# Two rows per token of the last head, fetched one by one by SyncE

## What was changed

GpSimd gathers only 14 rows of head 7; choices 0 and 1 of that head are fetched by SyncE into a buffer `side`, one transfer of 1 KB per token and choice, 256 per tile. Their table addresses (in bytes) are made from the row numbers: VectorE adds the head's offset, TensorE transposes the two columns to two rows, VectorE multiplies by the row's size, and SyncE loads 32 of them into registers at a time. `side` is single; the fetch for a tile waits until the tile before has been weighed. TensorE weighs the two rows in the last turn of head 7, ahead of that turn's own. The choice of the second four heads starts in turn 16 in place of 20, and the queries of the attention move behind it, to turns 20 and 21.

```diff
+SIDE_HEAD = H - 1
+SP_ROWS = 2
+SIDE = SP_ROWS
+SIDE_GROUPS = ((SIDE, 7), (7, 12), (12, TOPK))
+ROW_BYTES = 2 * D * 4
+LOADED = 32
...
+        side = sb("side", [P, SIDE, 2 * D])
+        side_f = sb("side_f", [P, SIDE])
+        side_at = sb("side_at", [SIDE, 2, P], U32)
+        table_bytes = table.bitcast(U8).flatten()
...
-        T_SIMS = (8, 9, 14, 15)
-        T_MORE_QUERIES = (12, 13)
-        T_KEYS = (8, 10, 16, 18)
-        T_PAIRS = (12, 20)
+        T_SIMS = (8, 9, 11, 13)
+        T_MORE_QUERIES = (20, 21)
+        T_KEYS = (8, 10, 12, 14)
+        T_PAIRS = (12, 16)
+        T_SIDE = 20
...
+        def fetch(queue, kind, t, j, q0, q1, landed):
+
+            _, picks = nc.values_load_multi_w_load_instructions(
+                side_at[j:j + 1, t.p, q0:q1], engines=(kind,), min_val=0, max_val=(H * NKEY * NKEY - 1) * ROW_BYTES,
+                skip_runtime_bounds_check_because="it is made of two keys' numbers and a head's")
+            for q in range(q0, q1):
+                queue.dma_start(side[q:q + 1, j, :].bitcast(U8),
+                                table_bytes[bass.ds(picks[q - q0], ROW_BYTES)].unsqueeze(0)).then_inc(landed, 16)
...
+            def side_rows(t):
+                sp.wait_ge(side_ready, t.n + 1)
+
+                sp.wait_ge(side_done, t.n + 1)
+                sp.sem_inc(side_go, 1)
+                for j in range(SP_ROWS):
+                    for q0 in range(0, P, LOADED):
+                        fetch(sp, mybir.EngineType.SP, t, j, q0, q0 + LOADED, sp_landed)
...
             with sp.Fori(0, TILES // 2 - 2) as i:
                 load_after(Tile(i + 1, 0))
                 store(Tile(i, 0))
+                side_rows(Tile(i + 1, 0))
                 load_after(Tile(i + 1, 1))
                 store(Tile(i, 1))
+                side_rows(Tile(i + 1, 1))
...
-                    for group, (j0, j1) in enumerate(ROW_GROUPS):
+                    for group, (j0, j1) in enumerate(pool_groups(h)):
...
+                if SIDE_HEAD // QUAD == d:
+                    V.tensor_scalar(side_f[:, :], row_f[:, SIDE_HEAD % QUAD, 0:SIDE],
+                                    float(SIDE_HEAD * NKEY * NKEY), None, ALU.add).then_inc(side_cols, 1)
...
+            def side_addresses(t):
+                dve.wait_ge(side_psum, t.n + 1)
+                V.tensor_scalar(side_at[:, t.p, :], ps_hid[0:SIDE, 0, :], float(ROW_BYTES), None,
+                                ALU.mult).then_inc(side_ready, 1)
...
+                if j1 == TOPK and h == SIDE_HEAD:
+                    pe.wait_ge(sp_landed, (t.n + 1) * (16 * P * SP_ROWS))
+                    for j in range(SIDE):
+                        ins = mm(acc, diag[:, b, j, :], side[:, j, :], start=False, stop=False)
+                    ins.then_inc(side_done, 1)
...
+            def turn_side(t):
+                pe.wait_ge(side_cols, t.n + 1)
+                T.transpose(ps_hid[0:SIDE, 0, :], side_f[:, :], ident[:, :]).then_inc(side_psum, 1)
```

More of the change, by code:

```diff
@@ L11 @@
 U32 = mybir.dt.uint32
+U8 = mybir.dt.uint8
 I32 = mybir.dt.int32
@@ L81, in restart, with pool_groups @@
         self.count = 0
+def pool_groups(h):
+    return SIDE_GROUPS if h == SIDE_HEAD else ROW_GROUPS
 def build(nc, x, adj, gat_wT, gat_a, wq_pk, keysT, wq, table, wo, w_msg, w_upd, bias, wr, br, w1, b1, w2, b2, out):
@@ L256, in build @@
         rows_landed = [sems(f"rows_landed{h}_", NG) for h in range(H)]
+        side_cols = sem("side_cols")
+        side_psum = sem("side_psum")
+        side_ready = sem("side_ready")
+        sp_landed = sem("sp_landed")
+        side_done = sem("side_done")
+        side_go = sem("side_go")
         pool_go = sem("pool_go")
@@ L345, in _ @@
             load_after(Tile(0, 0))
+            side_rows(Tile(0, 0))
             load_after(Tile(0, 1))
+            side_rows(Tile(0, 1))
             with sp.Fori(0, TILES // 2 - 2) as i:
@@ L349, in _ @@
                 store(Tile(i, 0))
+                side_rows(Tile(i + 1, 0))
                 load_after(Tile(i + 1, 1))
                 store(Tile(i, 1))
-            for i in range(TILES // 2 - 2, TILES // 2):
-                store(Tile(i, 0))
-                store(Tile(i, 1))
+                side_rows(Tile(i + 1, 1))
+            for p in range(2):
+                store(Tile(TILES // 2 - 2, p))
+                side_rows(Tile(TILES // 2 - 1, p))
+            for p in range(2):
+                store(Tile(TILES // 2 - 1, p))
             for p in range(2):
@@ L638, in step @@
                         if turn == T_SUMS: f_adjacency(nxt)
-                        for q in range(4):
-                            if turn == T_KEYS[q]: keys_first(nxt, q)
-                            if turn == T_KEYS[q] + 1: keys_rest(nxt, q)
                         for d in range(2):
@@ L650, in step @@
                                 pair_weights(nxt, d)
+                        if turn == T_SIDE: side_addresses(nxt)
+                        for q in range(4):
+                            if turn == T_KEYS[q]: keys_first(nxt, q)
+                            if turn == T_KEYS[q] + 1: keys_rest(nxt, q)
                 own.restart()
@@ L671, in begin @@
                     pair_weights(t, d)
+                side_addresses(t)
                 own.restart()
@@ L863, in begin @@
                 f_queries(t, 1, 1)
-                f_queries(t, 2, 4)
-                f_queries(t, 3, 5)
                 for d in range(2):
@@ L870, in begin @@
                             diagonals(t, 0, group)
+                f_queries(t, 2, 4)
+                f_queries(t, 3, 5)
                 own.restart()
@@ L913, in weigh @@
                 slot, b = h % SLOTS, h % 2
-                j0, j1 = ROW_GROUPS[group]
+                j0, j1 = pool_groups(h)[group]
+                first, last = pool_groups(h)[0][0], TOPK - 1
                 if group == 0:
@@ L920, in weigh @@
                 acc = ps_kv[b][:, 0:2, :].rearrange("p a b -> p (a b)")
+                if j1 == TOPK and h == SIDE_HEAD:
[3 more added lines that the diff above has]
+                    ins.then_inc(side_done, 1)
                 for j in range(j0, j1):
-                    ins = mm(acc, diag[:, b, j, :], rows[:, slot, j, :], start=j == 0, stop=j == TOPK - 1)
+                    ins = mm(acc, diag[:, b, j, :], rows[:, slot, j, :], start=j == first, stop=j == last)
                 if j1 == TOPK:
@@ L979, in f_queries @@
                     if not first:
-                        pe.wait_ge(sim_used, t.n * 4 - 1 + part)
+                        pe.wait_ge(q_copied, t.n * 4 - 1 + part)
                 else:
-                    pe.wait_ge(sim_used, t.n * 4 + part - 1)
+                    pe.wait_ge(sim_used, t.n * 4 + part + 1)
                 w = wq_pk_sb if part < 2 else wq_sb
@@ L989, in similarities @@
             def similarities(t, q):
-                pe.wait_ge(q_copied, t.n * 4 + (2, 2, 3, 4)[q])
+                if q < 2:
+                    pe.wait_ge(q_copied, t.n * 4 + 2)
+                else:
+                    pe.wait_ge(sim_used, t.n * 4 + q - 1)
                 for side in range(2):
@@ L995, in similarities, with t_wo @@
                 ins.then_inc(sim_ready, 1)
-            def t_wo(t):
+            def turn_side(t):
+                pe.wait_ge(side_cols, t.n + 1)
+                T.transpose(ps_hid[0:SIDE, 0, :], side_f[:, :], ident[:, :]).then_inc(side_psum, 1)
+            def t_wo(t, behind):
                 pe.wait_ge(at_oT_done, t.n * 4 + 4)
+                pe.wait_ge(side_ready, t.n + 1 + behind)
                 for h in range(H):
@@ L1049, in step @@
                     if prev:
-                        if turn == T_WO: t_wo(prev)
+                        if turn == T_WO: t_wo(prev, 1)
                         if turn == T_NORM2: turn_xn(prev, 2)
@@ L1061, in step @@
                             if turn == T_SIMS[q]: similarities(nxt, q)
+                        if turn == T_SIDE: turn_side(nxt)
             def begin(t):
@@ L1072, in begin @@
                 f_queries(t, 1, first=True)
-                similarities(t, 0)
-                similarities(t, 1)
+                for q in range(4):
+                    similarities(t, q)
                 f_queries(t, 2)
                 f_queries(t, 3)
-                similarities(t, 2)
-                similarities(t, 3)
                 pe.wait_ge(consts_spread, SPREAD)
+                turn_side(t)
             def end(t):
@@ L1085, in end @@
                 attend(t, H // 2 - 1)
-                t_wo(t)
+                t_wo(t, 0)
                 turn_xn(t, 2)
@@ L1095, in _ @@
             pe.sem_inc(kv_copied, 2)
+            pe.sem_inc(side_done, 1)
             pe.wait_ge(consts_made, POOL_CONSTS)
```

## The computation

```python
q = (x @ Wq_pk).reshape(b, n, P, HEADS, DIM_KEY).transpose(2, 0, 1, 3, 4)
sim = jnp.einsum('pbnhd,pkhd->pbnhk', q, pk_keys)
scores, idx = jax.lax.top_k(sim, PK_TOPK)                  # 16 of 128 keys, twice
...
final_scores, pk_idx = jax.lax.top_k(score, FINAL_TOPK)    # 16 of the 256 pairs
final_indices = jnp.take_along_axis(index, pk_idx, axis=-1)
final_scores = jax.nn.softmax(final_scores, axis=-1)
...
ind = indices + offsets[None, None, :, None]
k = jnp.einsum('bnhk,bnhkd->bnhd', kv_scores, keys_table[ind])
v = jnp.einsum('bnhk,bnhkd->bnhd', kv_scores, values_table[ind])
sim = jnp.einsum('bihd,bjhd->bhij', q, k)                  # then causal softmax, v, Wo
```

## Baseline

| | us |
|---|---|
| median of 3 runs (lowest to highest) | 10360.0 (10357.75 to 10381.9) |
| the profiled execution, its own time | 10359.3 |
| its span in the profile | 10357.1 |
| GpSimd busy, 8209 instructions | 7775.2 (75%) |
| TensorE matmul busy | 6773.4 (65%) |
| VectorE busy | 4336.3 (42%) |
| ScalarE busy | 3679.5 (36%) |
| DMA engines, mean busy share of the queue of the gathers | 36.1% |

### Profiler output for the unedited kernel

How to read it: one execution, slowest core, us unless ns; L and a number is a source line. 1 busy time by engine, 2 the same in 40 slices (tenths; PEclk the granted TensorE clock), 3 DMA queues, 4 the chain that set the end, 5 groups by cost and what they waited for, 6 DMA issues and landing times.

```text
span 10357.1 us, 101225 instructions
## 1 busy us (share of the span) xinstructions
PE 6773.4 (65%) x26176; PEld 5458.2 (53%) x26176; DVE 4336.3 (42%) x20426; ACT 3679.5 (36%) x12801; POOL 7775.2 (75%) x8209
## 2 busy tenths in 40 slices
PE   5666666666666666666666666666666666666665
PEld 4555555555555555555555555555555555555554
DVE  4434434344343443443434434344344343443432
ACT  3333333333333333333333333333333333333332
POOL 6777777777777777777777777777777777777776
PEclk7777877877778788787887888888878888888887
DMA  3333333333333333333333333333333333333333
GB/s 97 106 106 107 107 106 106 107 106 107 106 107 107 106 107 106 107 107 106 107 106 106 107 106 107 107 106 107 106 107 106 106 107 106 106 107 106 106 106 90
DMA packets 425909, 1095.71 MB, mean 106 GB/s; under 512 B 143104, under 2 KB 162688, under 8 KB 425216
## 3 DMA queue, kind: packets, MB, share of 16 engines
q0 software_dynamic: 393216, 1074.27, 36.1%
q1 hardware_dynamic: 32000, 13.45, 0.5%
HBM read 1082.99 MB, written 4.19 MB: 105 GB/s over the span
## 4 chain that ended last, share of the span: by engine, by line
POOL 75%; issue 24%; DVE 0%; PE 0%; POOLq 0%; DMA 0%; ACT 0%; DVEq 0%; ACTq 0%
POOL rows L388 75%; POOLq L384 0%; PE ps_kv L904 0%; DMA rows<-in_table_dram,row_idx 0%; POOLq L385 0%; PE ps_sim L904 0%; PE ps_c L904 0%; PE ps_hid L904 0%; POOLq L382 0%; DVE hid_e L608 0%; POOLq L393 0%; DVE apart L538 0%; DVE row_f L541 0%; PE ps_at L904 0%; DVE left L476 0%
## 5 line engine op out<-in xcount | busy, mean ns | idle before, releaser
L388 POOL DMA_INDIRECT rows<-in_table_dram,row_idx x8192 | 7771.2, 949 | 2539.9 <-issue 2531.4
L904 PE MATMUL ps_kv<-rows,diag 128*128 128x256 f32 x16384 | 5447.7, 498 | 3532.3 <-DMA rows<-in_table_dram,row_idx 3530.9
L904 PEld LDWEIGHTS ps_kv<-rows,diag 128*128 128x128 f32 x16384 | 3988.4, 252 | 4663.8 <-DMA rows<-in_table_dram,row_idx 2406.3
L725 ACT ACTIVATE diag<-ident,row_w 128x128 f32<-128x128 f32 x8192 | 2544.3, 391 | 84.5 <-issue 76.5
L420 DVE TENSOR_TENSOR at_sm<-ps_at,causal 128x256 f32<-128x256 f32 x256 | 108.7, 425 | 2471.9 <-PE ps_at L904 2471.9
L742 ACT ACTIVATE at_p<-at_sm,at_negmax 128x128 f32<-128x128 f32 x512 | 201.3, 394 | 1539.6 <-DVE at_negmax L422 1539.6
L731 ACT COPY kv_sb<-ps_kv 128x256 f32<-128x256 f32 x512 | 189.5, 370 | 1288.7 <-PE ps_kv L904 1288.7
L737 ACT COPY kT_sb<-ps_at 128x256 f32<-128x256 f32 x256 | 95.4, 372 | 1090.9 <-PE ps_at L934 1090.9
L752 ACT COPY at_oT_sb<-ps_at 128x256 f32<-128x256 f32 x256 | 93.9, 367 | 1010.9 <-PE ps_at L904 1010.9
L411 DVE SCALAR_TENSOR_TENSOR ln_c<-ln_r,ln_ve 128x1 f32<-128x1 f32 x256 | 56.2, 220 | 858.2 <-ACT ln_r L712 858.2
L538 DVE TENSOR_TENSOR apart<-ps_pair,top_place 128x640 f32<-128x640 f32 (+1 forms) x256 | 355.7, 1389 | 15.6
(11 more groups left out here) (146 smaller groups left out, 6201.8 us busy)
## 6 DMA issues: line engine op xcount, KB each, us to landing
rows<-in_table_dram,row_idx POOLq DMA_INDIRECT x8192, 2.8
x_in<-in_x_dram SPq DMA_DIRECT2D x64, 64.0 KB, 1.9
out_dram<-out_sb SPq DMA_DIRECT2D x64, 64.0 KB
adj_in<-in_adj_dram SPq DMA_DIRECT2D x64, 32.0 KB
wq_pk_sb<-in_wq_pk_dram SPq DMA_DIRECT2D x1, 512.0 KB, 4.6
keys_sb<-in_keysT_dram SPq DMA_DIRECT2D x2, 256.0 KB, 5.8
wq_sb<-in_wq_dram SPq DMA_DIRECT2D x1, 512.0 KB, 6.5
wo_sb<-in_wo_dram SPq DMA_DIRECT2D x1, 512.0 KB, 7.3
```

Of the source, the lines that this page charges most:

```text
L388: pool.indirect_dma_start(out=rows[:, slot, j, :], out_offset=None, in_=table, in_offset=bass.IndirectOffsetOnAxis(ap=row_idx[:, t.p, h, j ...
L725: ins = A.activation(diag[:, h % 2, j, :], ident[:, :], ACT.Copy, scale=row_w[:, t.p, h, j:j + 1])
L904: return T.matmul(out, lhsT, rhs, start=start, stop=stop)
```

## A guess before measuring

The prediction took GpSimd's gathers to bound the kernel from end to end: 10360 us, less 161 us for 128 gathers, plus 3 us for the start, gave 10202 us, range 10190 to 10600 us.

## On the chip

New time over old: 0.9843, so faster.

The changed kernel takes 10202.23 us (median of 4 runs, 10199.9 to 10205.02) against 10359.35 us before: ratio 0.9843, 95% interval 0.9826 to 0.9861, or 157 us less. Executions of one kernel fall into two levels some 24 us apart, for a cause that no run shows (the kernel before took 10357.58 to 10360.0 us or 10381.69 to 10386.48 us), and the changed kernel was seen in the lower one alone, so a difference is taken within one level.

What follows compares the result with a forecast made beforehand.

Steps and rivals of the forecast that it cites:

- The main cause: GpSimd's row-gather line bounds the kernel end to end; 128 gathers fewer at 1.259 us each save 161 us.
- The sooner choice: Second choice moved from turn 20 to 16: crowds VectorE in turns 8 to 19, expected not to reach GpSimd.
- SyncE's loop: SyncE's fetch, landing and weighing must fit one tile, about 158 us; 256 transfers at 0.52 us make 133 us.
- The budget for a load: On SyncE, some 20 us left per tile, or 2.5 us for each of eight loads of 32 addresses; no row priced it.
- The rival: Each address costs 0.1 us more; SyncE sets the pace at 164 us per tile, about 10590 us; slower: 0.32.
- The small terms: In the sum: 3 us added for the start, and 161 us subtracted for 128 gathers at 1.259 us.

## Afterwards

### Why the prediction was right, and where its terms were off

**The main cause.** The forecast was that GpSimd, which issues one gather after another from start to end, sets the time, so that 128 gathers fewer give about 161 us; measured were 157 us. This is shown: with the 128 gathers taken away and nothing fetched in their place the kernel took 161 us less than before (ratio 0.9845), and with the whole change it is 157 us less (ratio 0.9843), each against the kernel before that ran beside it. In the trace the gathers' busy and idle time together fell by 157.8 us, and the span by 157.7 us.

That GpSimd waits for nothing had been read from the label "issue" on its idle time. The label does not show it by itself: with four rows per token fetched by SyncE it also stood on 63 gaps of some 53 us in which GpSimd waited for TensorE. For the kernel before the reading holds all the same, because its longest idle time is the 45.0 us ahead of the first gather, and no gap between two gathers is longer than 0.32 us. From the view of GpSimd's waits before (us in total, times, longest):

```profile
POOL rows L388 <- issue: 2531.4, 8164, 45.0
POOL rows L388 <- PE ps_kv L904: 8.5, 28, 0.3
```

**The sooner choice.** The choice of the second four heads four turns sooner was expected to crowd VectorE without reaching GpSimd. With this reordering alone and all gathers kept, the ratio was 0.9999 (0.9990 to 1.0009): it does not reach GpSimd, and no part of the gain comes from there. Whether VectorE was crowded is not shown. The order was meant to have the addresses made in time, and SyncE waited for them only once, 51.7 us at the start; what the old order would have cost was not run.

**SyncE's loop.** This was the open term, and the step whose size was off. From the 0.52 us between two input loads, 256 transfers were put at 133 us, and with the unpriced address loads the loop was thought to fit with little room; slower had a chance of 0.32. It fits with much room. The trace shows 0.331 us per transfer and 2.13 us per load of 32 addresses, 99.71 us for the fetch and some 53 us per tile in which SyncE waits. Of the 0.19 us by which a transfer was put too high, some 0.10 us are a shorter issue (0.228 us recorded for a row into one partition, 0.33 us for an input load into 128) and some 0.09 us a shorter gap: between the two input loads the trace has a register operation of 43 ns and a register move of 29 ns, between two transfers of a fetch the move alone. Why the issue is shorter no run shows. The budget for a load, 2.5 us, was near the 2.13 us measured by luck: it had been got as what was left over, not as a price. As long as the loop fits, its length does not enter the time, so the number that came out is not owed to this step.

The Trainium skill (Runtime: NRT & Kernel Launch, section "Instruction fetch mechanics") gives about 200 ns per register for a register load, even in bulk, where it speaks of loads from HBM. By that figure a load of 32 would take 6.4 us as an estimate, eight of them 51 us, and with 133 us of transfers SyncE's loop would have been too long. The trace decides otherwise for this load, which reads the on-chip buffer `side_at`: 2.13 us for 32 is 67 ns each.

**The rival.** The way to slower was that an address costs 0.1 us more than the 0.52 us to bring and use, and SyncE sets the pace. It cost less: 0.331 + 2.13 / 32 = 0.40 us in all. The mechanism is real, only not at two rows. With three rows per token fetched by SyncE, it waited 93.2 us for TensorE in the whole run in place of 2357.4, and the kernel took 10148.5 us; with four it took 13429.79 us, at 208.89 us per turn of SyncE's loop. At two rows the loop is about 99.71 us of fetch, 2.1 us for the first load, 1.2 us for landing (read from the chain of the kernel with four rows) and some 2 us of weighing, 105 us, against 158 us on GpSimd.

**The small terms.** The sum had 3 us for a longer start. The start did not change (first gather at 49.9 us, 49.8 before). The 161 us were a little too large: 1.259 us per gather had counted the 45 us ahead of the first gather as gaps; from first to last start it is 1.2532 us, or 160.4 us for 128, some 0.8 us less. The spacing after is 1.2535 us, which is 2.4 us over 8063 gathers. That the total came out to the microsecond is luck: these two errors together happened to be as large as the 3 us, and four executions of the changed kernel alone differ by 5 us. Without the fetch the spacing was 1.2534 us, so the fetch is not shown to be its cause.

### What to carry to other kernels

Where one engine issues work from end to end and its idle time is all issue gaps, an item taken off it gives its pitch (1.2532 us here), and one can see in advance what the gain will be, as long as the helper's own loop is shorter. For that loop write down every step that cannot overlap (wait, load of addresses, transfers, landing, use) and set the sum against the tile. Two rows per token, 105 against 158 us, cost nothing that could be measured; three, 157.6 against 157.0 in the profiled execution, gave the best time (10148.5 us) but executions up to 10190.37 us; four, 209 against some 156, cost 29%. Read the helper's slack from what it waits for: with two rows some 53 us per tile, and the third row made the fetch 51 us longer and used nearly all of it. That idle time is issue gaps is to be read from the gaps themselves, all alike and short (0.30 us here), and not from the label alone.

### What the runs showed of the hardware

SyncE issued a 1 KB transfer with its address in a register every 0.331 us on average. The trace records 0.228 us for each, against 0.43 us for most loads of constants at the start of the kernel before, one of which is:

```profile
2.34 0.43 SPq L340 DMA_DIRECT2D gat_w_sb<-in_gat_wT_dram  x1
```

The 0.228 us is issue, not movement: with four rows per token fetched by SyncE the chain shows 1.20 to 1.23 us more, after the last transfer's record, until its data had landed. The Trainium skill says so too (Perfetto Trace Analysis, section "DMA Instruction — HWDGE (DVE, Sync)"): the recorded window ends when the issuing engine has pushed its semaphore, and the data's movement is not in it.

With two rows per token the fetch cost the gathers almost nothing, although the page counts both queues against the same 16 DMA engines: a gather was busy 949 ns and landed after a median of 2.8 us, before and after. With three and four rows its mean was 951 ns. The queues' part of the page after (packets, MB, share of 16 engines):

```profile
q0 software_dynamic: 387072, 1057.48, 36.1%
q1 hardware_dynamic: 64768, 30.30, 1.2%
```

SyncE's queue went from 0.5% to 1.2%. It carried 32000 packets before, so each of the 16384 transfers came to two packets.
